# Attention and mixture-of-experts layer on eight cores: two buffers for the weighted values, and a new order of TensorE's work at the pair boundary

**Trace summary.** The page is one execution under the profiler, slowest core; times in us unless marked ns, Lnnn a source line. Parts: engine busy times, 40 slices in busy tenths (PEclk is TensorE's granted clock), DMA queues, the critical chain, the costliest instruction groups (busy, mean ns, idle before and its releaser), DMA issues.

```text
span 197.4 us, 5359 instructions; the slowest of 8 cores (190.3 to 197.4 us)
## 1 busy us (share of the span) xinstructions
PE 168.3 (85%) x1668; PEld 124.1 (63%) x1668; DVE 122.1 (62%) x316; ACT 102.0 (52%) x244; POOL 82.7 (42%) x126
## 2 busy tenths in 40 slices
PE   6399888999994998999499899974997899988780
PEld 2275556667674865765388567554864679988670
DVE  0359967877654478674554787654697325636773
ACT  0554468785554258665442776544576623425300
POOL 7396324445523343522231548976679100010032
PEclk9969999999996699999958999997899999999999
DMA  5799931205435000170520005330000003000000
GB/s 131 189 290 207 219 130 42 70 3 115 100 84 132 0 3 0 38 178 3 144 75 0 0 3 125 90 88 22 5 0 0 3 3 96 12 0 3 0 28 27
DMA packets 15322, 13.12 MB, mean 66 GB/s; under 512 B 9280, under 2 KB 11200, under 8 KB 15296
## 3 DMA queue, kind: packets, MB, share of 16 engines
q1 hardware_dynamic: 15008, 12.53, 25.9%
q10 hardware_dynamic: 288, 0.27, 0.5%
HBM read 4.14 MB, written 0.26 MB: 22 GB/s over the span
## 4 chain that ended last, share of the span: by engine, by line
PE 64%; issue 9%; DVE 9%; ACT 7%; DMA 5%; SPq 2%; POOL 2%; DVEq 0%; POOLq 0%; ACTq 0%
PE ps_z L592 16%; PE ps_t L572 10%; PE ps_s L540 9%; PE ps_m L460 6%; PE ps_s L518 5%; PE ps_m L604 5%; PE ps_s L460 5%; ACT probs L770 3%; DMA zs<-zt 3%; DMA raw<-xT 2%; SPq L322 2%; PE ps_s L503 2%; DVE pt L747 1%; PE ps_z L460 1%; DVE negmax L872 1%
## 5 line engine op out<-in xcount | busy, mean ns | idle before, releaser
L340 POOL TENSOR_SCALAR probs<-probs,rinv 128x128 f32<-128x128 f32 (+7 forms) x64 | 47.7, 746 | 68.1 <-DVE rinv L878 67.9
L872 DVE TENSOR_REDUCE negmax<-ps_s 128x1 f32<-128x128 f32 (+7 forms) x64 | 48.2, 753 | 19.6 <-PE ps_s L503 19.5
L770 ACT ACTIVATE probs<-ps_s,negmax 128x128 f32<-128x128 f32 (+7 forms) x64 | 47.7, 746 | 4.2 <-DVE negmax L872 3.6
L745 ACT COPY pt<-ps_t 128x384 f32<-128x384 f32 (+5 forms) x48 | 23.1, 480 | 32.0 <-PE ps_t L572 31.7
L592 PE MATMUL ps_z<-pt,v 128*64 128x256 f32 (+1 forms) x320 | 38.4, 368 | 1.2 <-DVE pt L747 1.2
L540 PE MATMUL ps_s<-qk 64*128 64x320 f32 (+3 forms) x96 | 29.4, 417 | 8.6 <-ACT probs L770 8.6
L747 DVE COPY pt<-ps_t 128x384 f32<-128x384 f32 (+5 forms) x48 | 26.5, 551 | 15.2 <-PE ps_t L572 15.2
L572 PEld LDWEIGHTS ps_t<-ident,probs 64*128 64x128 f32 x576 | 25.1, 145 | 12.3 <-issue 11.2
L572 PE MATMUL ps_t<-ident,probs 64*128 64x64 f32 x576 | 30.2, 236 | 2.2 <-DVE pt L747 1.2
L540 PE MATMUL ps_s<-kq 64*128 64x320 f32 (+3 forms) x96 | 29.2, 415 | 1.3 <-ACT probs L770 1.3
L592 PEld LDWEIGHTS ps_z<-pt,v 128*64 128x64 f32 x320 | 20.7, 136 | 10.9 <-issue 2.7
(11 more groups left out here) (124 smaller groups left out, 207.3 us busy)
## 6 DMA issues: line engine op xcount, KB each, us to landing
kq<-qk SPq DMA_DIRECT2D x8, 512.0 KB, 6.4
kq<-qk SPq DMA_DIRECT2D x8, 256.0 KB, 3.8
zs<-zt SPq DMA_DIRECT2D x16, 128.0 KB, 2.4
raw<-w_gate_up SPq DMA_DIRECT2D x2, 512.0 KB, 5.4
pw<-proj SPq DMA_DIRECT2D x1, 512.0 KB, 9.2
wd<-w_down SPq DMA_DIRECT2D x1, 512.0 KB, 7.9
raw<-w_qk SPq DMA_DIRECT2D x1, 384.0 KB, 8.5
raw<-xT ACTq DMA_DIRECT2D x1, 256.0 KB, 3.4
```

Of the source, the lines that this page charges most:

```text
L340: nc.gpsimd.tensor_scalar(row, row, rinv[:, h, g % RING:g % RING + 1], SCALE, ALU.mult, ALU.mult).then_inc(probs_done, 1)
L745: nc.scalar.copy(dst, src).then_inc(evac_act, 1)
L770: nc.scalar.activation(probs[:, h, g % RING, 0:w], score_tile(g, h), ACT.Exp, bias=negmax[:, h, g % RING:g % RING + 1], accum_out=rowsum[: ...
L872: nc.vector.tensor_reduce(negmax[:, h, g % RING:g % RING + 1], score_tile(g, h), AX.X, ALU.max, negate=True).then_inc(max_done, 1)
```

**Old kernel.**

| What | Value |
|---|---|
| Median of 3 runs | 199.15 us (197.43 to 211.51) |
| Profiled execution: time | 198.94 us |
| Profiled execution: span of the slowest core | 197.4 us |
| Spans of the eight cores | 190.3 to 197.4 us |
| Mean granted clock of TensorE, by core | 0.948 (core 0, the slowest) to 0.990 (core 7, the quickest) |
| TensorE matmul busy | 168.3 us, 85% |
| VectorE, ScalarE, GpSimd busy | 122.1, 102.0, 82.7 us |
| Transposes' matmuls, line 572 | 30.2 us |
| Weighted values' matmuls, line 592 | 38.4 us |
| ScalarE idle ahead of the copies into `zt`, line 783 | 17.7 us over 16 copies |

**Task.**

```python
q = einsum('bse,hde->bhsd', x, Wq) + bq        # the same for k and v
scores = where(causal, -inf, einsum('bhsd,bhtd->bhst', q, k) / scale)
att = softmax(scores) / scale
z = einsum('bhst,bhtd->bhsd', att, v).reshape(b, s, h * dh)   # no transpose back
x = layernorm(x + z @ proj)
# then a feed-forward block: gate logits, softmax, the best 2 of 16 experts, SiLU(x w_gate) * (x w_up), w_down,
# plus one shared expert; x = layernorm(x + routed + shared)
```

**Patch.** There are three edits. The weighted values get a second buffer: even pairs write `zt[0]`, odd ones `zt[1]`, which is a part of `pt` (parity 0, key tiles 6 and 7) that holds no probabilities; the copy into it waits for the transfers of the pair before the last one, not of the last. The third projection of the next pair goes from offset 13 to offset 9, for the pairs after the second (the list's first entry, for the second pair, is untouched). And at offset 8, where the wide tiles begin, the scores are issued ahead of the weighted values; before, they stood behind them, as the scores of offset 1 still stand behind the other work of their turn.

```diff
-QK_TURNS = [[7, 9, 11, 15]] + [[3, 7, 13, 15]] * (NPAIR - 2)
+QK_TURNS = [[7, 9, 11, 15]] + [[3, 7, 9, 15]] * (NPAIR - 2)
...
-        zt = sb("zt", [P, S])
+        zt = [sb("zt", [P, 2, BANK]), pt[:, :, 0, QT - 2:QT].rearrange("p h k i q -> p h (k i q)")]
...
                             sp.dma_start(zs[odd * DH:(odd + 1) * DH, :, head, :],
-                                         zt[head * DH:(head + 1) * DH, odd * BANK:(odd + 1) * BANK]
+                                         zt[n % 2][head * DH:(head + 1) * DH, odd]
                                          .rearrange("p (q r) -> p q r", r=DH)).then_inc(z_moved, 16)
...
-                    late = 1 < turn < TURNS and turn % (2 * QT) in (1, QT)
+                    late = 1 < turn < TURNS and turn % (2 * QT) == 1
                     if turn >= T_LAG:
                         transposes(*divmod(turn - T_LAG, 2))
                     if turn < TURNS and not late:
...
                     act.wait_ge(pv_done, gm + 1)
                     if m == 0:
-                        at_least(act, z_moved, n * 64)
+                        at_least(act, z_moved, (n - 1) * 64)
                     rows = 2 * P // H
-                    dst = zt[:, :].rearrange("p (o q i) -> p o q i", o=2, q=HP)[:, :, :, m * rows:(m + 1) * rows]
+                    dst = zt[n % 2][:, :, :].rearrange("p o (q i) -> p o q i", q=HP)[:, :, :, m * rows:(m + 1) * rows]
```

**Forecast.** The prediction took the kernel to be bound, where the change acts, by a chain closing over the weighted values' buffer. From 199.15 us it took 6.8 for the gaps and 4.5 for the clock: about 187.8 us, range 183.5 to 194.0.

**After the run.** New time over old: 0.9585, so faster.

| What | Before | After |
|---|---|---|
| Median | 199.87 us (197.43 to 211.51, 4 runs) | 190.21 us (188.76 to 191.05, 4 runs) |
| Ratio | | 0.9585, 95% interval 0.9447 to 0.9723 |
| Profiled execution: time | 198.94 us | 190.93 us |
| Span of the slowest core | 197.4 us (core 0) | 189.4 us (core 6) |
| Span of the quickest core | 190.3 us (core 7, clock 0.990) | 184.7 us (core 5, clock 0.992) |

The change makes the kernel faster by 4.2%. Ratios leave out executions in which the chip was disturbed. The page after is that of core 6, the slowest. This is its granted clock in 40 slices.

What follows compares the result with a forecast made beforehand.

Steps and rivals of the forecast that it cites:

- The gaps were put at 6.8 us: TensorE's waits at three pair boundaries, together 8.6 us: the second buffer, earlier scores and moved projection gain 6.5 to 7 us.
- I leave 0.5 us of each gap standing: At the three pair boundaries, 0.5 us of each TensorE wait stays, more at the last, which has no projection.
- The clock was put at 4.5 us: Stretches behind the three gaps, at clock 0.53 to 0.57, would be 7.5 us shorter at 2.4 GHz; 4.5 us counted.
- I count this as zero: Projection moved from offset 13; its two evacuations, about 0.7 us each, stand between exponentials and maxima at offset 9: zero.
- the prediction's strongest way to the other side: Evacuations at offset 9 delay the wide tiles' exponentials; gap moves to offset 11, clock still falls: 197, up to 200 us.

**Why the prediction was right, and where its terms were off.**

The prediction was 187.8 us, 183.5 to 194.0, faster with a chance of 0.89; measured were 190.21 us. The outcome and the mechanism were right. Three sizes were not, two of them cancelled, and a loss on another core stood nowhere in the sum.

**The cause.** ScalarE's copy of the weighted values waited at three pair boundaries for the transfers that empty its one buffer; the next exponentials stood behind it, and TensorE idled 2.7 to 3.0 us each time, with the clock falling behind most of these gaps. The second buffer is enough for the whole gain of the slowest core: alone it brought 199.0 to 189.86 us (ratio 0.954); the full change measured 190.21 us (ratio 0.959, with a wider interval). The Trainium skill, "TensorE: Matmul & The Clock Gate", section "Architectural detail: the array is 16× 32×32, not 1× 128×128", calls ScalarE's queue strictly first in, first out; the trace before agrees, as the exponential behind the copy of 60.26 us began only at 60.89, though its row maxima were ready at 59.01.

**The gaps were put at 6.8 us; they were worth 4.0 us.** This is taken from the stretch between ScalarE's last copy of the first pair and the last projection out, which holds all three gaps. Before, core 7 took 108.01 us for it, about 1.7 us of them for a half clock behind its first gap; after, cores at full clock took 102.35 us. The failed step is "I leave 0.5 us of each gap standing". At offset 10 of the first boundary the gap is indeed gone, but TensorE now waits 0.67 us ahead of the scores of offset 8 and 0.64 us at offset 11. At the third boundary it waits 1.56 us at offset 8 and 0.96 us at offset 10, where before it had waited 0.96 us for the weighted values and 2.85 us at offset 10. Moving work in front of a wait also moves the wait.

**The clock was put at 4.5 us; it was worth about 7.0 us on the slowest core.** Before, core 0 took 113.38 us for the same stretch and after the change 102.35 us, 11.0 us less; without the 4.0 us of the gaps this leaves 7.0 us, near the 7.5 us that its stretches at a clock of 0.53 to 0.57 add up to. After, the clock was 1.00 at all three places on that core, though not on every core. That idle time is the cause was shown with matmuls of zeros put into the gaps of the kernel before: with the wait untouched the time fell from 199.0 to 195.66 us, and behind the first two boundaries the clock fell on none of the eight cores, where before it had fallen on eight and on seven. The Trainium skill, "TensorE: Matmul & The Clock Gate", section "HAM oscillation — how this bites in real kernels", describes waits for transfers between bursts of matmuls, after which the next burst starts cold. The waits that this section of the Trainium skill draws are of about 3 to 5 us. The traces here agree on the pattern and show it behind shorter ones: 2.7 to 3.0 us of idle TensorE, and a clock of 0.53 to 0.57 behind them on core 0.

On core 0 the two sizes cancel: 4.0 and 7.0 us measured against 6.8 and 4.5 us counted, 11.0 against 11.3 us. That this sum came out is luck.

**"I count this as zero" for the moved projection.** With it left at offset 13, and the other two parts in, the same stretch took 103.6 us against 102.35 us: the move is worth 1.2 us. It works as filler for the idle time, more than its two evacuations cost. That they would hold up the exponentials and move the gap to offset 11 was the prediction's strongest way to the other side; it happened, but at a size of 0.64 us.

**What the prediction did not have: other cores and the start of the kernel.** It reasoned from the slowest core as if its rank would stay. Core 0 fell from 197.4 to 184.8 us, by 12.6 us, of which 1.6 us are an earlier start. But after the change core 6 was the slowest, at 189.4 us, and so the slowest span fell by only 8.0 us. Its trace shows one long wait that core 0 does not have, at offset 8 of the first pair:

```profile
26.44 0.60 PE L540 MATMUL ps_s<-qk 64*128 64x320 f32 x1 [3.21 <-DMA kq<-qk]
```

and behind it 5.6 us at half the clock:

```profile
26.40:32.00 5.60, 5.56 (x38) 4.09 (x39) 2.81 (x5) 1.64 (x4) 0.69 (x1) 0.50 0.10 33
```

The wait and half of that stretch are 6 us; part of it is made up, as core 6 had come to this place about 1.2 us earlier than the quickest core. From the last copy of the first pair on, core 6 took 102.3 us like the others. The second slowest, core 4 at 188.3 us, lost 2.2 us by the clock at the third boundary, where the new order left 1.56 us of wait at offset 8.

**What stays open.** These first scores wait for the first head-swap transfers, and the change puts them ahead of the weighted values in the first pair too. Waits of 1.9 us for them stood on the slowest core of both variants that had the scores ahead (the new order alone, and the change without the moved projection), while with the buffer alone the longest was 0.4 us and in the kernel before 0.8 us. But the weighted values that stood ahead of them are only 0.8 us of work, and the larger transfers of that core took a median of 11.3 us to land against 5.5 to 8.9 us on the others, so most of the 3.21 us may be chance. Leaving the first pair in the old order would tell; it was not tried. For the slowest core it is not shown that the new order adds anything to the buffer: 190.21 us with both, 189.86 us with the buffer alone. Other cores gain by it. The quickest took 184.7 against 186.0 us, and the middle of the eight cores 185.1 to 185.8 us in the four executions against 186.8 to 187.7 us, though the two kernels were not run side by side. From the last copy of the first pair to the last projection out the cores took 102.3 to 104.6 us with both, and 103.0 to 104.7 us with the buffer alone. Keeping the order for the first two gaps only was not tried.

**What to carry to other kernels.**

Price a wait of TensorE in two terms: the idle time, and what the clock costs behind it; here the second was the larger on the slowest core, 7.0 against 4.0 us. Before moving work about, look for the one buffer whose emptying by transfers holds an in-order engine: in the time of the slowest core, one more buffer brought here what three edits together did. And read the cores that were spared as well as the slowest, since the slowest after the change may be slow for another reason.

**What the runs showed of the hardware.**

- Adding work made the kernel faster: 20 matmuls of zeros (2.34 us) in each of three gaps saved 3.3 us in all, as the clock of core 0 stayed at 2.4 GHz instead of falling to a mean of 0.53 to 0.57 of that.
- Splitting the idle time helps as well. With 0.67, 1.16 and 0.79 us of idle time with work between, the clock stayed at 1.00 on all eight cores; a piece of 2.10 us with 1.56 us not far ahead of it was followed by 0.76 on one core, and by 1.00 on five cores with pieces of 2.0 to 2.1 us.
- It is no sharp rule in these traces: with the buffer alone, the same pieces of 0.98 and 0.81 us left core 0 at 1.00 and core 1 at 0.76. Before the change, core 7 kept 1.00 behind gaps of 2.77 and 2.83 us.
- What can be counted is on how many of the eight cores the clock fell behind each gap (below 0.9 over some stretch of 4 us), in one execution of each kernel:

| Kernel | First gap | Second | Third |
|---|---|---|---|
| Before | 8 | 7 | 3 |
| Full change | 0 | 0 | 2 |
| Second buffer alone | 2 | 1 | 0 |
| New order alone | 0 | 0 | 3 |
| Zeros in the gaps | 0 | 0 | 2 |
| Buffer and scores, projection not moved | 0 | 0 | 3 |
